# A mixture-of-experts decoder layer: two adding scatters into one row per token replaced by plain scatters into two rows, summed on VectorE

## What was changed

`Y` gets one row for each token and choice, 2 x 2048 rows, number 2 t + k. The scatters write plainly, no longer wait for one another, and drop the rows of empty slots by a bounds check. `Y` isn't filled beforehand, so the four copies of `X` go, and the context loads of samples 1 to 3 become a loop. VectorE works out the row's k in one more operation per block. At the end eight loads of 512 KB bring `Y` into a new buffer `yl` (both rows of a token side by side), and VectorE adds the two halves to `X` one after the other, each add waiting for the one before, ahead of each sample's statistics.

```diff
--- before.py
+++ after.py
@@ -181,7 +181,7 @@
         e_f, void = sxx("e_f", [P, NBT]), sxx("void", [P, NBT])
         table = sxx("table", [P, 2, NBT], i32)
         XB = sxx("XB", [P, 3, RW])
-        nowhere = sxx("nowhere", [P, 1])
+        goal_f = sxx("goal_f", [P, NBT])
         goal_u = sxx("goal_u", [P, NBT], u32)
         share = sxx("share", [P, NBT, 2])
         xs_.close()
@@ -205,8 +205,13 @@
         sf("under_w2", [P, 2048])
         W2 = sf("W2", [P, E, FC, D])
         fs.close()
+        ts = ExitStack()
+        stl = stage_buffers(ts)
+        stl("under_yl", [P, 2 * PAIRS * D])
+        yl = stl("yl", [P, B, NT, TOP * D])
+        ts.close()
         XG = nc.dram_tensor("XG", (E * SLOTS_E, RW), f32, kind="Internal").ap()
-        Y = nc.dram_tensor("Y", (B * T + P, D), f32, kind="Internal").ap()
+        Y = nc.dram_tensor("Y", (B * T * TOP, D), f32, kind="Internal").ap()
 
         def bank(k, n=512, rows=P):
             return PS[0:rows, k, 0:n]
@@ -267,8 +272,7 @@
 
 
         ld_z = sem("ld_z")
-        ld_g, ld_y = sem("ld_g"), [sem(f"ld_y{k}") for k in range(B)]
-        y_begun = sem("y_begun")
+        ld_g, ld_y = sem("ld_g"), [sem(f"ld_y{k}") for k in range(2 * B)]
         ld_e, w_ok = [sem(f"ld_e{k}") for k in range(2)], sem("w_ok")
         ld_d, w2_ok = [sem(f"ld_d{k}") for k in range(2)], sem("w2_ok")
         iota_ok, low_ok, tok_ok = sem("iota_ok"), sem("low_ok"), sem("tok_ok")
@@ -281,6 +285,7 @@
         hT_mm, hc_ok, dn_mm, ys_ok, goal_ch, goal_ok = (sem(n) for n in (
             "hT_mm", "hc_ok", "dn_mm", "ys_ok", "goal_ch", "goal_ok"))
         share_ok = sem("share_ok")
+        acc_ok = sem("acc_ok")
         fln_ch, flnv_ok, flnr_ok, x3_ok, st_out = (sem(n) for n in ("fln_ch", "flnv_ok", "flnr_ok", "x3_ok", "st_out"))
         flnp_ok = sem("flnp_ok")
 
@@ -548,15 +553,9 @@
             sp.wait_ge(x1_ok, NT * B)
             sp.dma_start(G[:, :, :], gate.rearrange("(c p) e -> p c e", p=P)).then_inc(ld_g, 16)
 
-            def results_begin(b):
-                sp.wait_ge(x2_ok, NT * (b + 1) + 1)
-                sp.dma_start(Y[T * b:T * (b + 1), :].rearrange("(i p) d -> p i d", p=P), X[:, NT * b:NT * (b + 1), 0:D])\
-                    .then_inc(y_begun, 16)
-
-            for b in range(1, B):
+            with sp.Fori(1, B) as b:
                 for k in range(NB):
                     context_in(b, k)
-                results_begin(b - 1)
 
             sp.wait_ge(misc_mm, misc(B - 1, ("mrow", PAIRS - 1)) + 1)
 
@@ -580,12 +579,12 @@
                     load_down(e + 1)
                 sp.wait_ge(ld_d[e % 2], 16 * (e // 2 + 1))
                 sp.nop(nofuse=True).then_inc(w2_ok, 1)
-            results_begin(B - 1)
             for k in range(3):
                 sp.wait_ge(y_sc[k], 16 * len(range(k, NBLK, 3)))
-            for b in range(B):
-                sp.dma_start(X[:, NT * b:NT * (b + 1), 0:D], Y[T * b:T * (b + 1), :].rearrange("(i p) d -> p i d", p=P))\
-                    .then_inc(ld_y[b], 16)
+            for h in range(2 * B):
+                rows = slice(T * h, T * (h + 1))
+                sp.dma_start(yl[:, h // 2, 2 * (h % 2):2 * (h % 2) + 2, :], Y[rows, :].rearrange("(i p k) d -> p i (k d)", p=P, k=TOP))\
+                    .then_inc(ld_y[h], 16)
             for h in range(2 * B):
                 tb, i = h // 2, 2 * (h % 2)
                 sp.wait_ge(x3_ok, NT * tb + i + 2)
@@ -705,7 +704,7 @@
 
             pool.iota(ramp[:, 0, :], pattern=[[1, P]], base=0, channel_multiplier=0).then_inc(iota_ok, 1)
             pool.iota(ramp[:, 1, 0:NBT], pattern=[[P, NBT]], base=0, channel_multiplier=1).then_inc(iota_ok, 1)
-            pool.iota(ramp[:, 1, 48:48 + B * NT], pattern=[[P, B * NT]], base=0, channel_multiplier=1).then_inc(iota_ok, 1)
+            pool.iota(ramp[:, 1, 48:48 + B * NT], pattern=[[TOP * P, B * NT]], base=0, channel_multiplier=TOP).then_inc(iota_ok, 1)
             pool.wait_ge(iota_ok, 3)
             pool.tensor_copy(X[:, :, D:D + 1].rearrange("p t o -> p (t o)"), ramp[:, 1, 48:48 + B * NT]).then_inc(tok_ok, 1)
             pool.tensor_copy(number[:, :], ramp[:, 0, 0:NBT]).then_inc(low_ok, 1)
@@ -738,14 +737,8 @@
             def results_out(j):
                 pool.wait_ge(goal_ok, j + 1)
                 pool.wait_ge(ys_ok, j + 1)
-                if j == 0:
-                    pool.wait_ge(y_begun, 16 * (B - 1))
-                else:
-                    pool.wait_ge(y_sc[(j - 1) % 3], filled_times(j - 1))
-                if j == EARLY:
-                    pool.wait_ge(y_begun, 16 * B)
                 pool.indirect_dma_start(Y[:, :], bass.IndirectOffsetOnAxis(ap=goal_u[:, j:j + 1], axis=0), yb[:, j % 3, :], None,
-                                        compute_op=ALU.add).then_inc(y_sc[j % 3], 16)
+                                        bounds_check=B * T * TOP - 1, oob_is_err=False).then_inc(y_sc[j % 3], 16)
 
             for j in range(NBLK):
                 for s in FINISH.get((j, 0), []):
@@ -1383,7 +1376,6 @@
                     settled()
                     dve.tensor_copy(table[:, 1, cols], row_f[:, js]).then_inc(tab_ok, 1)
                 if n == 9:
-                    rt(dve.tensor_scalar(nowhere[:, :], place[:, 0:1], float(B * T), None, ALU.add))
                     rt(dve.tensor_tensor(own_e[:, :, :], own_e[:, :, :], wide(count[:, :], by_expert, 1), ALU.mult))
                     settled()
                     rt(dve.tensor_reduce(limit[:, :], own_e[:, :, :], AX, ALU.add))
@@ -1392,7 +1384,7 @@
                     settled()
                     rt(dve.tensor_tensor(void[:, cols], within[:, :], limit[:, :], ALU.is_ge))
                     settled()
-                    rt(dve.tensor_scalar(void[:, cols], void[:, cols], nowhere[:, 0:1], None, ALU.mult))
+                    rt(dve.tensor_scalar(void[:, cols], void[:, cols], 2.0 * B * T * TOP, None, ALU.mult))
 
             def step(b, s):
 
@@ -1479,12 +1471,13 @@
                 at = xb_in[j % 3]
                 settled()
                 dve.wait_ge(at, filled_times(j))
+                dve.scalar_tensor_tensor(out=goal_f[:, j:j + 1], in0=XB[:, j % 3, D + 1:D + 2], scalar=e_f[:, j:j + 1],
+                                         in1=XB[:, j % 3, D:D + 1], op0=ALU.is_equal, op1=ALU.add).then_inc(goal_ch, 1)
                 for k, same in ((0, ALU.not_equal), (1, ALU.is_equal)):
                     dve.scalar_tensor_tensor(out=share[:, j, k:k + 1], in0=XB[:, j % 3, D + 1:D + 2], scalar=e_f[:, j:j + 1],
                                              in1=XB[:, j % 3, D + 2 + k:D + 3 + k], op0=same, op1=ALU.mult).then_inc(goal_ch, 1)
-                dve.scalar_tensor_tensor(out=goal_u[:, j:j + 1], in0=XB[:, j % 3, D:D + 1], scalar=float(B * T - 1),
-                                         in1=void[:, j:j + 1], op0=ALU.min, op1=ALU.max).then_inc(goal_ok, 1)
-                dve.wait_ge(goal_ch, 2 * j + 2)
+                dve.wait_ge(goal_ch, 3 * j + 3)
+                dve.tensor_tensor(goal_u[:, j:j + 1], goal_f[:, j:j + 1], void[:, j:j + 1], ALU.max).then_inc(goal_ok, 1)
                 dve.tensor_tensor(share[:, j, 0:1], share[:, j, 0:1], share[:, j, 1:2], ALU.add).then_inc(share_ok, 1)
 
             def gated(j):
@@ -1515,8 +1508,18 @@
                     step(B - 1, s)
             results(NBLK - 1)
 
+            def combine(h):
+
+                tb, i = h // 2, 2 * (h % 2)
+                xi = X[:, NT * tb + i:NT * tb + i + 2, 0:D]
+                dve.wait_ge(ld_y[h], 16)
+                for k in range(TOP):
+                    if k >= 1:
+                        dve.wait_ge(acc_ok, TOP * h + k)
+                    dve.tensor_tensor(xi, yl[:, tb, i:i + 2, D * k:D * k + D], xi, ALU.add).then_inc(acc_ok, 1)
+
             def statistics_out(tb):
-                dve.wait_ge(ld_y[tb], 16)
+                dve.wait_ge(acc_ok, 2 * TOP * (tb + 1))
                 for i in range(NT):
                     ins = dve.bn_stats(ln_st[:, i, :], X[:, NT * tb + i, 0:D])
                 ins.then_inc(fln_ch, 1)
@@ -1531,6 +1534,8 @@
                 dve.tensor_scalar(ln_nm[:, tb % 2, :], ln_mv[:, :, 0], -1.0, None, ALU.mult).then_inc(flnv_ok, 1)
 
             for tb in range(B):
+                combine(2 * tb)
+                combine(2 * tb + 1)
                 statistics_out(tb)
 
         @block.tensor
```

## The computation

```python
def _L0_ffn_ref(x, gate_w, w1, w2, w3):            # TOP_K = 2, 8 experts, width 512
    xf = x.reshape(-1, 256)
    probs = softmax(einsum('td,ed->te', xf, gate_w))
    weights, idx = top_k(probs, 2)
    weights = weights / sum(weights, axis=-1, keepdims=True)
    x1 = silu(einsum('td,efd->tef', xf, w1))
    x3 = einsum('td,efd->tef', xf, w3)
    out_all = einsum('tef,edf->ted', x1 * x3, w2)
    expert_outs = take_along_axis(out_all, idx[:, :, None], axis=1)
    return einsum('tkd,tk->td', expert_outs, weights).reshape(orig_shape)
...
x = _layernorm(x + _L0_attn_ref(x, ...))
x = _layernorm(x + _L0_xattn_ref(x, ctx_768, ...))
x = _layernorm(x + _L0_ffn_ref(x, gate_w, w1, w2, w3))
```

## Baseline

| | before |
|---|---|
| time, median of 3 | 1333.44 us |
| profiled execution: its time, its span | 1332.92 us, 1331.2 us |
| TensorE busy | 1189.2 us (89%) |
| VectorE busy | 726.9 us (55%) |
| ScalarE busy | 593.7 us (45%) |
| GpSimd busy | 721.0 us (54%) |
| TensorE busy, 1080 to 1120 and 1120 to 1160 us | 38.87 and 38.26 of 40 us |
| one scatter into `Y`, issue to landing | 3.8 us (39 of them) |
| load of 512 KB of `Y`, issue to landing | 5.5 us median (4 issued together) |
| store of 256 KB, issue to landing | 2.1 us |

### One profiled run, no edit

One profiled execution on the slowest core, in us unless ns is written; L12 is line 12 of the kernel. 1 busy time (PEld: TensorE's weight loads), 2 busy tenths in 40 slices (PEclk: granted clock), 3 DMA queues, 4 the chain that ended last, 5 costly groups with the idle time before them and its releaser, 6 DMA issues.

```text
span 1331.2 us, 18857 instructions
## 1 busy us (share of the span) xinstructions
PE 1189.2 (89%) x6456; PEld 695.7 (52%) x6456; DVE 726.9 (55%) x1310; ACT 593.7 (45%) x1033; POOL 721.0 (54%) x621
## 2 busy tenths in 40 slices
PE   3588898847999999999999999999999899999991
PEld 2446464534555555555455565555555356566661
DVE  6475867646335774556674567654656744432222
ACT  3476757623444454344544444543543423222222
POOL 2273736430467875576787578695776322422222
PEclk8699898966999999999999999999998999999996
DMA  6590000010000000010000100000000852332224
GB/s 194 191 331 25 1 1 1 1 50 25 0 1 1 1 26 1 8 35 0 26 18 15 41 1 1 25 33 1 16 1 20 297 139 52 77 47 45 45 40 138
DMA packets 38926, 65.75 MB, mean 49 GB/s; under 512 B 4129, under 2 KB 31393, under 8 KB 38561
## 3 DMA queue, kind: packets, MB, share of 16 engines
q1 hardware_dynamic: 25376, 32.41, 7.6%
q10 hardware_dynamic: 6304, 22.76, 5.4%
q0 software_dynamic: 7152, 9.38, 4.3%
HBM read 50.96 MB, written 30.61 MB: 61 GB/s over the span
## 4 chain that ended last, share of the span: by engine, by line
PE 70%; DVE 12%; issue 6%; DMA 5%; ACT 5%; ACTq 1%; another core or an unknown queue 0%; POOL 0%; SPq 0%; POOLq 0%; DVEq 0%
PE PS L1777 15%; PE PS L1788 11%; PE PS L1680 10%; PE PS L1845 9%; DVE mxp L1421 5%; PE PS L1863 5%; DMA xt_raw<-in_xt 3%; PE PS L1693 3%; PE PS L1599 2%; PE PS L224 2%; PE PS L1578 2%; PE PS L1589 2%; PE PS L226 2%; PE PS L225 2%; PE PS L1854 1%
## 5 line engine op out<-in xcount | busy, mean ns | idle before, releaser
L692 POOL TENSOR_TENSOR acc<-acc,PX 128x1024 f32<-128x1024 f32 (+1 forms) x165 | 392.8, 2381 | 131.2 <-ACT PX L971 122.0
L971 ACT ACTIVATE PX<-PS 128x1024 f32<-128x1024 f32 (+1 forms) x208 | 212.4, 1026 | 261.1 <-PE PS L1777 253.8
L1421 DVE TENSOR_REDUCE mxp<-PS 128x2 f32<-128x804 f32 x256 | 242.2, 990 | 124.5 <-PE PS L1693 123.6
L1788 PE MATMUL PS<-PX,V 128*64 128x512 f32 (+1 forms) x832 | 210.0, 614 | 0.2 <-ACT PX L971 0.2
L747 POOL DMA_INDIRECT Y<-yb,goal_u x39 | 60.7, 1558 | 183.5 <-DVE yb L1502 144.1
L1845 PE MATMUL PS<-W,XBT 128*128 x312 | 147.1, 594 | 1.6 <-issue 0.8
L630 POOL TENSOR_SCALAR_AFFINE_SELECT A<-A 128x128 f32<-128x128 f32 x256 | 85.9, 351 | 105.2 <-ACT A L850 102.5
L850 ACT ACTIVATE A<-PS 128x512 f32<-128x512 f32 (+3 forms) x256 | 97.1, 446 | 63.2 <-PE PS L1589 56.2
L1777 PE MATMUL PS<-QH,KH 64*128 64x512 f32 (+1 forms) x416 | 103.0, 491 | 3.8 <-ACT PX L971 3.1
L1777 PEld LDWEIGHTS PS<-QH,KH 64*128 64x128 f32 (+1 forms) x416 | 38.3, 181 | 117.1 <-issue 82.0
L1788 PEld LDWEIGHTS PS<-PX,V 128*64 128x64 f32 (+1 forms) x832 | 48.7, 137 | 79.6 <-issue 73.0
(11 more groups left out here) (276 smaller groups left out, 2127.9 us busy)
## 6 DMA issues: line engine op xcount, KB each, us to landing
W<-in_w SPq DMA_DIRECT2D x24, 512.0 KB, 4.6
XB<-XG ACTq DMA_DIRECT2D x39, 130.0 KB, 2.1
X<-in_x SPq DMA_DIRECT2D x1, 2048.0 KB, 12.1
Y<-X SPq DMA_DIRECT2D x4, 512.0 KB, 3.2
X<-Y SPq DMA_DIRECT2D x4, 512.0 KB, 5.5
out<-X SPq DMA_DIRECT2D x8, 256.0 KB, 2.1
xt_raw<-in_xt SPq DMA_DIRECT2D x3, 512.0 KB, 7.4
c_raw<-in_ctxt SPq DMA_DIRECT2D x6, 200.0 KB, 2.7
```

Of the source, the lines that this page charges most:

```text
L692: ins = pool.tensor_tensor(sums[0:r], sums[0:r], PX[0:r, (NL * p + t) % NP, :, :], ALU.add)
L971: act.activation(PX[0:r, u % NP, :, :], PS[0:r, score_buffer(u):score_buffer(u) + 2, :], ACT.Exp, scale=XD ** -0.5)\
L1421: dve.tensor_reduce(mxp[:, p % 2, :, v % NT, v // NT:v // NT + 1].rearrange("p a o -> p (a o)"), PS[:, k:k + 2, 0:BW], AX, ALU.max)\
L1788: mm = pe.matmul(PS[rows, 4, :], V[0:LROWS[j], j, P * p + XD * half:P * p + XD * half + XD], PX[0:LROWS[j], u % NP, half, :], start=(j == ...
```

## On the chip

The kernel now needs 0.9% more time.

The changed kernel took 1346.62 us (median of 4 runs, 1344.27 to 1347.07) against 1333.82 us for the kernel before in the same comparison: a ratio of 1.009, 95% interval 1.0075 to 1.0106, or 10 to 14 us slower. The forecast was 1343.0 us with a range up to 1345.5; the measured time lies 1.1 us above that range.

What follows compares the result with a forecast made beforehand. TensorE was taken to bound the expert blocks, VectorE's serial adds the tail: load issued at about 1309.7 plus 31.1 us gives 1340.8 against a span of 1331.2, +9.6, so 1343.0 us measured (1339.5 to 1345.5).

Steps and rivals of the forecast that it cites:

- The price of an add: After the last matmul: sixteen dependent 128x512 adds on VectorE, about 0.72 us each with semaphore, 11.5 us in all.
- way to no slowdown: Adds between SBUF operands twice as fast, loads setting the tail, plain scatters returning nearly 3 us: 1333.3 us; faster 0.03, same 0.04.
- VectorE, not the DMA, sets the end: Tail after the last matmul: a sample costs VectorE 4.9 us, its two loads need 2.9 us.
- The gain at the last scatter: Last scatter into `Y`: no wait for its predecessor, landing at about 1310.1 instead of 1311.51 us; gain 1.4 to 2, say 1.8.
- "almost nothing" in the block stage: Expert blocks: TensorE sets the pace, busy 40.00 of 40 us, so the scatter, copy, loop and VectorE changes barely move time.
- its rival: No slowdown: double-speed adds, plus nearly 3 us of TensorE idling in the first blocks given back: 1333.3 us; faster 0.03, same 0.04.

Runs made afterwards that it cites:

- the new end alone: Kernel before plus only `yl`, its eight loads, the sixteen adds and their waits; scatters and copies of X unchanged: 1345.34 us against 1334.97, ratio 1.0074.
- second profile of the unedited changed kernel: Changed kernel run and profiled once more, nothing edited: 1348.03 us, ratio 1.0075, profiled span 1346.3 us.

## Looking back

### Why the forecast had the direction right and the size too small

**The main cause.** The change is slower because the sum that the scatters did in DRAM became sixteen adds on VectorE, behind the last matmul, where nothing hides them. From the last multiplication by `share` to the end of the span (the end, below) the kernel took 25.9 us before and 33.9 after, +8.0 of the measured +12.8. With the adds left out the end fell to 26.5 us and the time by 8.6 us; with the new loads and adds put alone into the old kernel the time rose by 10.4 us. There the end grew by 10.8; the plain scatters give back 2.8 of it. That part was forecast, at +9.6.

**The price of an add.** The forecast took 0.69 us, 0.72 with its semaphore, from a gate multiplication of 128x512 that has one operand in PSUM. The adds, with both operands in SBUF, took 0.69 us each, at most 2.77 for four. The Trainium skill, "VectorE: DVE Perf Modes", section "The TRN2 errata — SBUF-src ops pay a fixed extra latency per instruction", states 691 ns for this size in fp32, and the trace agrees. The forecast's way to no slowdown counted on adds at double speed; the 0.69 us rule it out. The Trainium skill, "VectorE: DVE Perf Modes", section "Why `tensor_tensor` can't do 2×_2P or 4×", states that the second tensor takes the read port that such a mode would need.

**VectorE, not the DMA, sets the end.** The forecast had a sample cost 4.9 us of VectorE against 2.9 us of loads. Right: after the first load VectorE has no idle time up to its last statistics, a sample taking 4.81 us, and with the adds left out a sample came every 2.7 us, each waiting 0.6 us for its loads.

**The gain at the last scatter.** Under-sized. The forecast let the load of `Y` start 1.8 to 1.9 us earlier, taking the landing of an adding scatter, 3.63 us. The last plain one landed in 2.10 us, so the gain was 2.8 us (from the last multiplication by `share` to the load 3.5 us instead of 6.3). Together with 30.4 us from the load's issue on instead of 31.1, the end came out 1.6 us better than forecast (+8.0 instead of +9.6). This error and the next have opposite signs; that the total missed the upper bound by only 1.1 us is in part luck.

**The step that failed: "almost nothing" in the block stage.** The forecast held the 39 expert blocks to be bound by TensorE and so unmoved, and even allowed its rival the 3 us that TensorE idles in the first of them. In fact this idle time grew. In three profiles of kernels with the changed block stage (as it is, with the adds left out, with the context loads unrolled) the blocks took 239.3, 240.3 and 240.8 us against 236.2 before, 3.1 to 4.6 more. One profile, of the fastest execution seen of the changed kernel, had 234.1. +8.0 and +3.1 to +4.6 make 11.1 to 12.6 us, inside the measured 10 to 14. The times say the same without the profiles' blocks: the new end alone cost 10.4 us, the plain scatters give back 2.8 of it, and the change cost 12.8, not 7.6.

The excess is a stop near 1150 us, during and just behind the last four of the eight scatters, 1.3 us apart, by which GpSimd sends the last sample's rows into `XG` (the burst). TensorE idles there for 1.7 us in the kernel before and 3.6 to 4.5 us in those three, where ScalarE and VectorE stop too and resume together. A part of the excess is the granted clock: where TensorE had stood still for 2.8 to 3.6 us on end it fell to 0.50 (1.2 GHz) for about 3.3 us (seen in three profiles), and four multiplications took 3.55 us instead of 1.98 (context loads unrolled). In the second profile of the unedited changed kernel, with two stops of 2.2 us, it stayed at 1.00; so the clock follows the stop and doesn't cause it.

**What the stop hangs on.** On how closely these row scatters follow one another, as far as the times show: with each pair made to wait for the pairs before it the gap was gone, the blocks took 234.0 us, and the kernel was 6.4 us over the kernel before (median of 12 executions) instead of 12.5 to 12.8. The burst isn't enough to bring the stop about, since one profile of the changed kernel has the same burst and no gap. It isn't the adds nor the loop of context loads, each of which was taken away with the gap left. Whether the plain scatter into `Y` makes it longer is suggested and not shown: making only these scatters plain in the old kernel went with a gap of 2.8 instead of 1.7 us and blocks 2.3 us longer, in one profile, and the time was no different from before (1336.03 us), though the end was 2.6 us shorter. The new end alone left gap and blocks as they were.

**What stays open.** What the engines wait for is not in the trace. In the second profile of the changed kernel ScalarE and VectorE resume within 0.01 us of each other, released by something that the profile doesn't name, 0.9 us after the last packets of the burst; the same 0.9 us stand in the other three profiles of kernels with plain scatters that have the gap. The first guess was that their next instructions queue behind the burst on the DMA engines. The Trainium skill, "Runtime: NRT & Kernel Launch", section "Instruction fetch mechanics", states that each engine's sequencer fetches instructions in blocks through a DMA queue of its own, at a cost that is mostly hidden. The trace shows two such queues (54 and 39 packets over the span), and it speaks against the guess as far as they go: none of their packets lies in the stop of any of these four profiles (in this one the nearest at 1136.3 and 1155.5 us, the stop from 1147.7 to 1151.5), and the DMA engines are idle for part of the time between one scatter's packets and the next. A rival that no run here tests is that recording the profile holds the engines: the six profiles with a gap hold 31 to 67 records of a DMA having signalled its end over the burst, the two without one 119 and 208. If so, pacing the scatters would help by thinning out the records. Whether the missing records are a cause, an effect or neither is not shown.

### What to carry to other kernels

A reduction that a DMA does beside a busy TensorE isn't free once it is moved behind the last matmul: price the stretch after it engine by engine, each from a row of the trace with the same shape, and ask which engine is serial there. "The bound engine is busy, so nothing else matters" has to be checked at its few idle microseconds: here those grew from 1.7 to as much as 4.5 us at one place. And when one profile is faster than every timed run, take another before explaining the time by it, and see whether records are missing where the two differ.

### What the runs showed of the hardware

- An indirect scatter of 128 rows of 1 KB that adds took 1.55 us on GpSimd and landed in 3.8 us (median of 39); the plain one took 0.98 us and landed in 2.4 us (median of 39), the last one in 2.1.
- A burst of eight indirect scatters 1.3 us apart coincided with a stop of three compute engines in four of five profiles with plain scatters into `Y` (TensorE idle for 2.8 to 4.5 us in all); with waits between the pairs there was none, in one profile. What links the two is open.
- After TensorE had stood still for 2.8 to 3.6 us on end, the granted clock was 0.50 (1.2 GHz) for about 3.3 us, in three profiles; after two stops of 2.2 us it stayed at 1.00.
- Eight loads of 512 KB issued together brought a sample's megabyte every 2.7 us; VectorE's adds took 0.69 us each, while the loads were arriving and after.
